# The end of an adapter kernel: unit order, a split last chunk, and the order of the stores

## The diff under test

The front units are thinned from 18 to 14 that GpSimd finishes (13 of them ahead of the last pair, one between the last pair's sum and the last turn), and the 18 others stand behind the last turn. Units of the third and fourth quarter alternate there, and each store of the second half waits for the units that it covers. The last chunk is loaded, turned and summed in two halves, the last pair's two chunks in separate sums, and the second piece of x is issued one chunk later.

```diff
-POOL_UNITS = 18
+POOL_UNITS = 14
+UP_ORDER = list(range(HALF_UNITS)) + [v + q * QUARTER_UNITS for v in range(16, 24) for q in range(2)]
-UP_COUNT = (2, 1, 2, 1, 2, 1, 2, 1, 2, 1, 3)
+UP_COUNT = (2, 1, 1, 1, 2, 1, 1, 1, 2, 1)
-UP_BEFORE_LAST = 20
-UP_BEFORE_TURN = 21
-X_LOAD_AT = {0: 0, 1: 1, 3: 2, 6: 3, 9: 4, 11: 5, 14: 6, 17: 7}
+UP_BEFORE_LAST = sum(UP_COUNT)
+UP_BEFORE_TURN = 14
+X_LOAD_AT = {0: 0, 2: 1, 3: 2, 6: 3, 9: 4, 11: 5, 14: 6, 17: 7}
+LAST_PARTS = 2
...
+            def store(b, rows, cols):
+                for e in range(UP_UNITS):
+                    ub, urows, ucols = unit_at(e)
+                    if ub == b and rows.start <= urows.start < rows.stop and cols.start <= ucols.start < cols.stop:
+                        if e < POOL_UNITS:
+                            sp.wait_ge(pool_final, e + 1)
+                        else:
+                            sp.wait_ge(dve_final, e - POOL_UNITS + 1)
+                sp.dma_start(out_rows[b, :, rows, cols], xs[:, b, rows, cols]).then_inc(out_stored, 16)
...
+            for a in range(LAST_PARTS):
+                sp.wait_ge(wt_ready, 2 * CHUNKS - W_RING)
+                sp.dma_start(w[:, W_RING - 1].rearrange("p (a z) -> p a z", a=LAST_PARTS)[:, a], last_w[:, a]
+                             ).then_inc(last_loaded[a], 16)
             for b in range(B):
-                sp.wait_ge(pool_final, (b + 1) * I // HALF_I)
-                sp.dma_start(out_rows[b, :, :, 0:HALF], xs[:, b, :, 0:HALF]).then_inc(out_stored, 16)
+                store(b, slice(0, I), slice(0, HALF))
-            sp.wait_ge(pool_final, POOL_UNITS)
-            for v in range(UP_UNITS - QUARTER_UNITS, UP_UNITS):
-                sp.wait_ge(dve_final, v - POOL_UNITS + 1)
-                b, rows, _ = unit_at(v)
-                sp.dma_start(out_rows[b, :, rows, HALF:D], xs[:, b, rows, HALF:D]).then_inc(out_stored, 16)
+            for b in range(B):
+                for i0 in range(0, I, QUARTER_I):
+                    store(b, slice(i0, i0 + QUARTER_I), slice(HALF, D))
...
+            for a in range(LAST_PARTS):
+                k = slice(a * K // LAST_PARTS, (a + 1) * K // LAST_PARTS)
+                dve.wait_ge(last_loaded[a], 16)
+                nc.vector.transpose(wt[:, tslot].rearrange("p r (k j) -> p k r j", j=QUAD)[:, k],
+                                    w[:, W_RING - 1].rearrange("p (k r h) -> p k r h", r=R, h=QUAD)[:, k]
+                                    ).then_inc(wt_ready, 1)
+            add_up_group(2 * GROUPS - 2)
             add_up_group(2 * GROUPS - 1)
...
+            def sum_last(h, part, ready, a):
+                pe.wait_ge(wt_ready, ready)
+                low = 1
+                for r in range(R):
+                    place = 2 * (r % 2) + h
+                    last = nc.tensor.matmul(a[TILE * place:TILE * (place + 1), part],
+                                            st[:, r, low * TILE:(low + 1) * TILE],
+                                            wt[:, (CHUNKS - PAIR + h) % T_RING_U, r, part],
+                                            start=False, stop=r >= 2 and part.stop == COLS)
+            sum_last(0, slice(0, COLS), 2 * CHUNKS - 1, last_acc)
+            for a in range(LAST_PARTS):
+                part = slice(a * COLS // LAST_PARTS, (a + 1) * COLS // LAST_PARTS)
+                last = sum_last(1, part, 2 * CHUNKS + a, last_acc)
+            last.then_inc(pair_summed, 1)
+            for e in range(UP_BEFORE_LAST, UP_BEFORE_TURN):
+                up_unit(e)
+            turn_up_group(2 * GROUPS - 1)
+            for e in range(UP_BEFORE_TURN, UP_UNITS):
+                up_unit(e)
```

More of the change, by code:

```diff
@@ L58 @@
 UP_UNITS = HALF_UNITS + 2 * QUARTER_UNITS
-POOL_UNITS = 18
+POOL_UNITS = 14
+UP_ORDER = list(range(HALF_UNITS)) + [v + q * QUARTER_UNITS for v in range(16, 24) for q in range(2)]
+assert sorted(UP_ORDER) == list(range(UP_UNITS))
 UP_RING = 3
@@ L68 @@
 UP_FIRST = 19
-UP_COUNT = (2, 1, 2, 1, 2, 1, 2, 1, 2, 1, 3)
+UP_COUNT = (2, 1, 1, 1, 2, 1, 1, 1, 2, 1)
 UP_AT = {UP_FIRST + n: list(range(sum(UP_COUNT[:n]), sum(UP_COUNT[:n + 1]))) for n in range(len(UP_COUNT))}
-UP_BEFORE_LAST = 20
-UP_BEFORE_TURN = 21
-assert sum(UP_COUNT) == POOL_UNITS
-X_LOAD_AT = {0: 0, 1: 1, 3: 2, 6: 3, 9: 4, 11: 5, 14: 6, 17: 7}
+UP_BEFORE_LAST = sum(UP_COUNT)
+UP_BEFORE_TURN = 14
+X_LOAD_AT = {0: 0, 2: 1, 3: 2, 6: 3, 9: 4, 11: 5, 14: 6, 17: 7}
+LAST_PARTS = 2
 def later(count, back):
@@ L137, in hyper_adapter @@
         w_loaded = [sem(f"w_loaded{n}") for n in range(W_RING)]
+        last_loaded = [sem(f"last_loaded{a}") for a in range(LAST_PARTS)]
         x_loaded = [sem(f"x_loaded{h}") for h in range(X_PIECES)]
@@ L169, in hyper_adapter, with unit_at @@
         block = ctx.enter_context(nc.Block())
-        def unit_at(v):
+        def unit_at(e):
+            v = UP_ORDER[e]
             if v < HALF_UNITS:
@@ L178, in unit_at, with unit_x, unit_sums @@
             return v // (I // QUARTER_I), slice(i0, i0 + QUARTER_I), slice(quarter * QD, (quarter + 1) * QD)
-        def unit_x(v):
-            b, rows, cols = unit_at(v)
+        def unit_x(e):
+            b, rows, cols = unit_at(e)
             return xs[:, b, rows, cols]
-        def unit_sums(v, bank_or_copy):
-            b, rows, cols = unit_at(v)
+        def unit_sums(e, bank_or_copy):
+            b, rows, cols = unit_at(e)
             return bank_or_copy.rearrange("p (i d) -> p i d", d=cols.stop - cols.start)
@@ L223, in _ @@
                 turn(it)
-            for t in range(CHUNKS):
+            for t in range(CHUNKS - 1):
                 if t in X_LOAD_AT:
@@ L228, in _ @@
                 load_chunk(CHUNKS + t, wdu_chunks[t // SLOTS * SLOTS + ORDER[t % SLOTS]], t % W_RING)
+            last_w = wdu_chunks[CHUNKS - 1].rearrange("p (a z) -> p a z", a=LAST_PARTS)
+            for a in range(LAST_PARTS):
+                sp.wait_ge(wt_ready, 2 * CHUNKS - W_RING)
+                sp.dma_start(w[:, W_RING - 1].rearrange("p (a z) -> p a z", a=LAST_PARTS)[:, a], last_w[:, a]
+                             ).then_inc(last_loaded[a], 16)
             stores = 0
             for b in range(B):
-                sp.wait_ge(pool_final, (b + 1) * I // HALF_I)
-                sp.dma_start(out_rows[b, :, :, 0:HALF], xs[:, b, :, 0:HALF]).then_inc(out_stored, 16)
+                store(b, slice(0, I), slice(0, HALF))
                 stores += 1
-            sp.wait_ge(pool_final, POOL_UNITS)
-            for v in range(UP_UNITS - QUARTER_UNITS, UP_UNITS):
-                sp.wait_ge(dve_final, v - POOL_UNITS + 1)
-                b, rows, _ = unit_at(v)
-                sp.dma_start(out_rows[b, :, rows, HALF:D], xs[:, b, rows, HALF:D]).then_inc(out_stored, 16)
-                stores += 1
+            for b in range(B):
+                for i0 in range(0, I, QUARTER_I):
+                    store(b, slice(i0, i0 + QUARTER_I), slice(HALF, D))
+                    stores += 1
             sp.wait_ge(out_stored, 16 * stores)
@@ L303, in _, with finish_unit @@
                 turn(it)
-            def finish_unit(v):
+            def finish_unit(e):
                 dve.wait_ge(bu_added, DOWN_UNITS)
-                dve.wait_ge(up_summed, v + 1)
-                nc.vector.tensor_tensor(unit_x(v), unit_sums(v, bank[v % BANK_RING][:]), unit_x(v), ALU.add
+                dve.wait_ge(up_summed, e + 1)
+                nc.vector.tensor_tensor(unit_x(e), unit_sums(e, bank[e % BANK_RING][:]), unit_x(e), ALU.add
                                         ).then_inc(dve_final, 1)
             dve.wait_ge(base_ready, 1)
-            for t in range(CHUNKS):
+            for t in range(CHUNKS - 1):
                 c, pair = CHUNKS + t, t // PAIR
@@ L317, in _ @@
                           summed if pair < T_RING // PAIR or pair >= ring else None)
-                if t % SLOTS == 2 and t > SLOTS:
+                if t % SLOTS == 2 and SLOTS < t < CHUNKS - PAIR:
                     add_up_group(c // SLOTS - 1)
-            for v in range(POOL_UNITS, UP_BEFORE_TURN):
-                finish_unit(v)
+            tslot = (CHUNKS - 1) % T_RING_U
+            for a in range(LAST_PARTS):
+                k = slice(a * K // LAST_PARTS, (a + 1) * K // LAST_PARTS)
+                dve.wait_ge(last_loaded[a], 16)
+                dve.wait_ge(pair_summed, (2 * CHUNKS - T_RING_U) // PAIR)
+                nc.vector.transpose(wt[:, tslot].rearrange("p r (k j) -> p k r j", j=QUAD)[:, k],
+                                    w[:, W_RING - 1].rearrange("p (k r h) -> p k r h", r=R, h=QUAD)[:, k]
+                                    ).then_inc(wt_ready, 1)
+            add_up_group(2 * GROUPS - 2)
             add_up_group(2 * GROUPS - 1)
-            for v in range(UP_BEFORE_TURN, UP_UNITS):
-                finish_unit(v)
+            for e in range(POOL_UNITS, UP_UNITS):
+                finish_unit(e)
         @block.scalar
@@ L375, in copy_down, with copy_up @@
                                      ACT.Relu, bias=bd_col[:]).then_inc(down_ready, 1)
```

(53 more changed lines are left out.)

## What the kernel has to compute

```python
dWd = ((h @ Wdd.T + bdd) * 0.1).reshape(B, N, D)   # Wdd: 65536 x 128
dWu = ((h @ Wdu.T + bdu) * 0.1).reshape(B, D, N)   # Wdu: 65536 x 128
down = relu(einsum('bld,bnd->bln', x, Wd + dWd) + bd)
up = einsum('bln,bdn->bld', down, Wu + dWu) + bu
return x + up
```

## Baseline

| what | value |
| --- | --- |
| device time, median of 3 | 220.11 us |
| profiled execution: its time, its span | 220.33 us, 218.4 us |
| mean granted TensorE clock (share of full) | 0.915 |
| TensorE matmul busy | 168.3 us (77%) |
| VectorE busy | 167.3 us (77%) |
| GpSimd busy | 61.5 us (28%) |
| DMA | 85.35 MB, mean 391 GB/s over the span |
| stream transposes of chunks (L265) | 64 of 2304 ns |
| units finished by VectorE (L308) | 14 of 690 ns |

### Profiler output for the unedited kernel

The page is one execution under the profiler, slowest core; times in us unless marked ns, Lnnn a source line. Parts: engine busy times, 40 slices in busy tenths (PEclk is TensorE's granted clock), DMA queues, the critical chain, the costliest instruction groups (busy, mean ns, idle before and its releaser), DMA issues.

```text
span 218.4 us, 2995 instructions
## 1 busy us (share of the span) xinstructions
PE 168.3 (77%) x1128; PEld 99.4 (46%) x1128; DVE 167.3 (77%) x103; ACT 52.0 (24%) x92; POOL 61.5 (28%) x41
## 2 busy tenths in 40 slices
PE   1066399677767394995999879998799999999930
PEld 0011163323314041482757438674386554697930
DVE  2865998799999999648486876868799999945840
ACT  2001003111120101150534315443153443441000
POOL 1000000000000000062845347543470787872000
PEclk9996758787969978899999999999999999999995
DMA  5999999999999999999999999999999999995498
GB/s 215 413 366 395 423 422 425 417 426 419 422 423 417 420 390 417 425 425 425 414 425 416 423 425 416 425 414 426 423 414 410 407 399 426 385 345 189 143 340 285
DMA packets 19635, 85.35 MB, mean 391 GB/s; under 512 B 1572, under 2 KB 9768, under 8 KB 10408
## 3 DMA queue, kind: packets, MB, share of 16 engines
q1 hardware_dynamic: 19624, 85.21, 96.7%
HBM read 76.81 MB, written 8.39 MB: 390 GB/s over the span
## 4 chain that ended last, share of the span: by engine, by line
DMA 56%; PE 24%; DVE 14%; issue 1%; SPq 1%; DVEq 0%
DMA w<-in_L_cond_Wdd_dram 30%; DMA w<-in_L_cond_Wdu_dram 27%; DVE wt L265 14%; PE bank L539 13%; PE acc L444 7%; PE dn L519 2%; PE bank L509 1%; PE gt L470 1%; SPq L193 0%; DVE xs L308 0%; SPq L220 0%; DVEq L307 0%
## 5 line engine op out<-in xcount | busy, mean ns | idle before, releaser
L265 DVE STREAM_TRANSPOSE wt<-w 128x2048 f32<-128x2048 f32 x64 | 146.7, 2304 | 32.7 <-DMA w<-in_L_cond_Wdu_dram 20.6
L444 PE MATMUL acc<-wt,st 128*32 128x512 f32 x512 | 74.7, 709 | 38.7 <-DVE wt L265 38.6
L420 POOL TENSOR_TENSOR xs<-xs,bu_all 128x1024 f32<-128x1024 f32 x16 | 37.8, 2362 | 124.7 <-PE bank L509 124.7
L444 PEld LDWEIGHTS acc<-wt,st 128*32 128x32 f32 x512 | 15.4, 121 | 79.4 <-issue 41.6
L519 PE MATMUL dn<-xt,wd_b 128*128 128x256 f32 x128 | 30.6, 382 | 0.0
L539 PE MATMUL bank<-wu_b,down 128*128 128x128 f32 (+1 forms) x192 | 30.4, 313 | 0.0
L539 PEld LDWEIGHTS bank<-wu_b,down 128*128 128x128 f32 x192 | 26.1, 191 | 6.3 <-issue 4.2
L425 POOL TENSOR_TENSOR xs<-up_s,xs 128x512 f32<-128x512 f32 x18 | 22.6, 1280 | 10.7 <-ACT up_s L382 10.7
L519 PEld LDWEIGHTS dn<-xt,wd_b 128*128 128x128 f32 x128 | 23.0, 190 | 3.4 <-issue 0.8
L333 ACT ACTIVATE g_rows<-acc 128x512 f32<-128x512 f32 x16 | 9.6, 600 | 50.9 <-PE acc L444 50.9
L365 ACT ACTIVATE xt<-bank 128x512 f32<-128x512 f32 x32 | 17.4, 595 | 17.6 <-PE bank L509 17.6
(11 more groups left out here) (22 smaller groups left out, 22.3 us busy)
## 6 DMA issues: line engine op xcount, KB each, us to landing
w<-in_L_cond_Wdd_dram SPq DMA_DIRECT2D x32, 1024.0 KB, 7.4
w<-in_L_cond_Wdu_dram SPq DMA_DIRECT2D x32, 1024.0 KB, 10.1
xs<-in_x_dram SPq DMA_DIRECT2D x8, 1024.0 KB, 12.2
out_dram<-xs SPq DMA_DIRECT2D x4, 1024.0 KB, 8.9
out_dram<-xs SPq DMA_DIRECT2D x8, 512.0 KB, 5.4
base_d<-in_L_cond_Wd_dram SPq DMA_DIRECT2D x1, 256.0 KB, 7.1
down<-in_L_cond_bdd_dram SPq DMA_DIRECT2D x1, 256.0 KB, 7.4
down<-in_L_cond_Wu_dram SPq DMA_DIRECT2D x1, 256.0 KB, 11.0
```

The costliest lines, as they stand in the source:

```text
L265: nc.vector.transpose(wt[:, tslot].rearrange("p r (k j) -> p k r j", j=QUAD), w[:, slot, :].rearrange("p (k r h) -> p k r h", r=R, h=QUAD) ...
L420: nc.gpsimd.tensor_tensor(xs[:, b, i0:i0 + UNIT_I], xs[:, b, i0:i0 + UNIT_I], bu_pair, ALU.add).then_inc(bu_added, 1)
L444: last = nc.tensor.matmul(a[TILE * place:TILE * (place + 1)], st[:, r, low * TILE:(low + 1) * TILE], wt[:, slot + h, r], start=low == 0 an ...
```

## Timing with the edit

New time over old: 0.9851, so faster.

The changed kernel takes 216.88 us (median of 6 runs, 215.86 to 218.2), the kernel before 219.98 us beside it. The ratio is 0.9851, with a 95% interval of 0.9815 to 0.9888: faster by 1.5%. The forecast was 217.5 us in a range of 215.6 to 219.6.

The account below looks back on a forecast made before the run. TensorE's work, then one store's landing, was to bound the end: last unit finished at 212.0, store landed at 215.0, plus 0.9 gives span 215.9 against 218.4; 2.5 us less makes 217.5 us, range 215.6 to 219.6.

Parts of the forecast that it names:

- The queue goes: Tail stores: eight last stores, 4.19 MB or 12.2 us, no longer queue behind the last unit, which had ended 8.0 us early.
- A nearly empty queue: Second-half stores: one ready about every 1.8 us against 1.5 us needed, so the last lands in about 3.0 us.
- TensorE's end: End of TensorE's work in the tail: about 1.6 to 1.9 us later than before, at 211.3 us.
- the sum of the last pair in separate parts: Last pair on TensorE: summed apart it uses two of four places at a time, estimated at twice 1.92 us.
- The span and the time: Whole kernel: span 215.9 us against 218.4, which is 2.5 us less, so time 217.5 us.
- The way to slower: Last chunk's wait uncovered: sum starts only at 196.3, TensorE ends near 216.5, time about 222.5 us; slower given 0.09.
- The piece of x: Loads of x: issuing the second piece later moves no bytes and was given nothing.

## Review

### Why the prediction was right

The main cause, as measured: the kernel before lost about 4.2 us because its eight stores of the second half became ready late and queued behind the last unit. With seven of the eight left out of the kernel before, it took 215.7 us instead of 219.86. The changed kernel gets most of that, 3.1 us in the first comparison (219.98 to 216.88 us) and 3.6 and 3.9 us in two later ones, since its units of the third and fourth quarter alternate behind an earlier last turn and the stores go out under TensorE's work.

**The queue goes.** The prediction said that the span would end some 3.9 us behind the last unit instead of 8.0 (3.0 us of landing and 0.9 us for the end). It was 4.4 us in the first trace of the changed kernel and 3.4 us in the two others. Putting the two quarters one after the other again, and nothing else, brought back the 8.0 us and 221.2 us, a ratio of 1.0044. This step held.

**A nearly empty queue.** It was said that with a store ready every 1.8 us the last one would find a nearly empty queue and land in about 3.0 us. In the first trace the transfers were busy from 200 to 212 us at 336 to 341 GB/s, because the last batch's first half, 1 MB, came into the queue at the same time. Leaving that 1 MB unstored brought the median landing from 4.2 to 3.0 us, but the time only from 216.58 to 216.47 us, and the stretch from the last addition to the end stayed (3.5 against 3.4 us). The picture was too clean, and no cost of that shows. The 1.0 us more at the end of the first trace came with landings that were all long, 3.8 us at the least against 2.9 and 3.0 us in the two others; why, no run shows.

**TensorE's end.** It was put at 211.3 us, and the three traces of the changed kernel have 211.23, 210.61 and 209.51 us. The first fits because two errors cancel there, which is luck. The prediction charged 1.9 us for the sum of the last pair in separate parts, on the estimate that matmuls in two of four places run at half the rate. Where the data was ready, the split sum took 1.95 us against 1.92 us for a whole pair, so that term was nearly nothing. The Trainium skill, TensorEngine Tiling (Array Packing), Key Properties, states that different tiles can run matmuls in parallel. Whether two of four places reach the full rate the measurement decides here, and why they do no run shows. What took the time instead was waiting, which the prediction left out of its sum. In the first trace TensorE waited 0.49 us for the pair before the last, and the last pair's sum lasted 3.06 us, because VectorE finished the last half at 192.59 us only. In the two other traces the first wait is absent and the sum lasted 2.84 and 2.36 us.

**The span and the time.** There is luck in the total as well. The forecast had a span of 215.9 us, where the six executions have a median of 214.3 us, and its time was 1.6 us above that span, where the six show 1.8 to 2.9 us. So 217.5 against 216.88 us is closer than the working behind it.

**The way to slower.** The prediction named it: units moved from the front no longer cover the wait for the last chunk. It was real, but the waits came to 0.4 to 1.6 us in the three traces and not to the 5 us of that rival. Loading and turning the last chunk in halves keeps it small: with the chunk whole the kernel took 217.81 us, a ratio of 0.989 against 0.983 to 0.985, and from the start of the last transposes to the end of the last addition 22.60 us against 21.75 us.

**What neither part does alone.** With the thin front but the old order the kernel was 0.4% slower than before (221.2 us); with the old front and a new order, 0.2% faster (219.5 us). In the latter the first fourth-quarter unit waited 1.58 us for the last addition to the weights, the first store was ready at 203.5 us, and eight stores at 340 GB/s need 12.3 us from there. The prediction credited the order with the whole; it needs the early turn too.

**The piece of x.** It was given nothing. Two trials gave -0.7 and +1.1 us for undoing it, so that is neither confirmed nor refuted below 1 us.

### What to carry to other kernels

Look at where the first and the last store of a result become ready, not only at when the last unit is done: if all pieces become ready in the last stretch, their bytes over the write rate are added to the end. Order the units so that each one completes a piece that can be stored, and let what the pieces depend on come early enough that bytes over rate fits under the compute that is left. Before charging a split matmul with lost overlap, find or make a trace in which its data is ready; a long row may be waiting and not work.

### What the runs showed of the hardware

A store of 512 KB with nothing ahead of it landed in 2.9 us, and stores ran at 336 to 341 GB/s from 200 to 212 us of the changed kernel, where the loads ran at 418 to 428 GB/s in the stretches of 5 us from 80 to 120 us. The Trainium skill, DMA: Bandwidth & Descriptors, Anatomy of one DMA, gives about 2.0 us fixed plus the bytes at 436 GB/s, for another issuing path; that would be an estimate of 3.2 us, close to the 2.9 us measured.

The transposes of the last chunk began at 188.54, 189.63 and 190.26 us in three executions of the same kernel, with spans of 213.7, 214.8 and 216.4 us. From that start to the end of the last addition each of them took 21.75 or 21.76 us. So the spread of that start passes whole into the end of the work; where it comes from no run shows. A difference of 0.3% between two such kernels came back as 0.5% in the other direction.
